# Second normalisation folded into centred weights and row factors; first residual added by TensorE

## The diff under test

- The first residual plus bias (`xb`) is added into the accumulation in `ps_u` by a matmul with the identity in two halves, ahead of the last group's projection; VectorE's addition to `y0` goes, and statistics and `g0` read `ps_u`.
- `x1`, the output of the second normalisation, isn't formed any more. TensorE transposes `z0`, its input. Weights are centred once in the setup (`centre` is the identity minus 1/F: `w1c` = centre @ W, `wac` = centre @ W @ a), which takes the mean out; the reciprocal deviation `rstd_x` is multiplied in per row later: into the 128 x 16 of both score terms (`sd_col`), into `wh` on its way out of PSUM (`scale_wh`, on VectorE where ScalarE copied before), and into `z0` where the last residual is added (`join`).
- The row of the second score term is now made by transposing `sd_col` broadcast over columns, where a matmul of 128x512 with `wa` broadcast made it.
- In the loop over row tiles, `neg_max` now stands ahead of `save_pT` in VectorE's list.

```diff
+        centre = sb("centre", [P, P])
+        w1c = sb("w1c", [P, F])
+        wac = sb("wac", [P, 2])
...
+            def rstd_of(done, w=slice(0, NT), dst=rstd_col):
...
-                rstd_of(i * 4 + 2)
-
-                act.wait_ge(shift_ready, i + 1)
-                for t in range(NT // 2, NT):
-                    ins = act.activation(x1[:, t, :], z0[:, t * P:(t + 1) * P], ACT.Identity,
-                                         bias=shift_col[:, t:t + 1], scale=rstd_col[:, t:t + 1])
-                ins.then_inc(x1_more, 1)
 
                 for half in range(NH):
                     s = slice(half * HALF, (half + 1) * HALF)
-                    act.wait_ge(x1T_ps, i * 2 + half + 1)
-                    act.activation(x1T[:, s], ps_u[:, s], ACT.Copy).then_inc(x1T_ready, 1)
-                act.wait_ge(wh_ps, i + 1)
-                act.activation(wh, ps[1][:], ACT.Copy).then_inc(wh_ready, 1)
-
-                act.wait_ge(s_ready, i + 1)
+                    act.wait_ge(z0T_ps, i * 2 + half + 1)
+                    act.activation(z0T[:, s], ps_u[:, s], ACT.Copy).then_inc(z0T_ready, 1)
+                rstd_of(i * 4 + 2, dst=rstd_x[:, :, 0])
+                act.wait_ge(sd_ready, i + 1)
...
+                pe.wait_ge(xb_ready, i * 2 + 1)
+                for half in range(NH):
+                    s = slice(half * HALF, (half + 1) * HALF)
+                    pe.matmul(ps_u[:, s], ident[:], xb[:, s], start=False, stop=False,
+                              skip_group_check=True)
                 project(len(GROUPS) - 1, 0)
                 project(len(GROUPS) - 1, 1)
...
-                    pe.wait_ge((x1_ready, x1_more)[half], i + 1)
+                    pe.wait_ge(z0_ready, i * 2 + half + 1)
                     for t in range(half * NT // 2, (half + 1) * NT // 2):
-                        mm = pe.transpose(ps_u[:, t * P:(t + 1) * P], x1[:, t, :], ident[:])
-                    mm.then_inc(x1T_ps, 1)
-                pe.wait_ge(wa_ready, 1)
+                        mm = pe.transpose(ps_u[:, t * P:(t + 1) * P], z0[:, t, :], ident[:])
+                    mm.then_inc(z0T_ps, 1)
+                pe.wait_ge(z0T_ready, i * 2 + 2)
+                for t in range(NT):
+                    mm = pe.matmul(ps_u[:, 2 * t:2 * t + 2], z0T[:, t * P:(t + 1) * P], wac[:],
+                                   start=True, stop=True)
+                mm.then_inc(sd_ps, 1)
                 if not last:
                     pe.wait_ge(v_ready, i + 2)
-                for half in range(NH):
-                    s = slice(half * HALF, (half + 1) * HALF)
-                    pe.wait_ge(x1T_ready, i * 2 + half + 1)
-                    pe.matmul(ps_rest[:, s], wa[:, 1:2].broadcast_to([P, P]), x1T[:, s],
-                              start=True, stop=True).then_inc(drow_ps, 1)
+                pe.wait_ge(sd_ready, i + 1)
                 for t in range(NT):
-                    mm = pe.matmul(ps_u[:, t:t + 1], x1T[:, t * P:(t + 1) * P], wa[:, 0:1],
-                                   start=True, stop=True)
-                mm.then_inc(s_ps, 1)
+                    mm = pe.transpose(ps_rest[:, t * P:(t + 1) * P],
+                                      sd_col[:, t, 1:2].broadcast_to([P, P]), ident[:])
+                mm.then_inc(drow_ps, 1)
                 if not last:
 
                     pe.wait_ge(lo_ready, i * 2 + 3)
                 for t in range(NT):
-                    mm = pe.matmul(ps[1][:, t * P:(t + 1) * P], x1T[:, t * P:(t + 1) * P], w1_nat[:],
+                    mm = pe.matmul(ps[1][:, t * P:(t + 1) * P], z0T[:, t * P:(t + 1) * P], w1c[:],
                                    start=True, stop=True)
                 mm.then_inc(wh_ps, 1)
...
+            pe.wait_ge(centred, 1)
+            pe.matmul(ps_small[:, 2 * P:3 * P], centre[:], w1_nat[:], start=True, stop=True
+                      ).then_inc(wa_ps, 1)
+            pe.wait_ge(wa_ready, 1)
+            pe.matmul(ps_sum[:, 0:2], centre[:], wa[:], start=True, stop=True).then_inc(wa_ps, 1)
+            pe.wait_ge(wa_ready, 3)
...
-                dve.wait_ge(xb_ready, i * 2 + 2)
                 for half in range(NH):
-                    s = slice(half * HALF, (half + 1) * HALF)
                     dve.wait_ge(o_ps, i * 2 + half + 1)
-                    step = mark(dve.tensor_tensor(y0[:, s], ps_u[:, s], xb[:, s], ALU.add))
-                    if half:
-                        take_stats(tiles(y0), HALF_TILES[0])
-                    else:
-                        first = step
-                        need(first)
-                need(step)
-                chain(take_stats(tiles(y0), HALF_TILES[1]))
+                    ins = take_stats(tiles(ps_u[:]), HALF_TILES[half])
+                chain(ins)
                 variance()
 
                 for t in range(NT):
-                    ins = dve.scalar_tensor_tensor(out=tiles(g0)[:, t, :], in0=tiles(y0)[:, t, :],
+                    ins = dve.scalar_tensor_tensor(out=tiles(g0)[:, t, :], in0=tiles(ps_u[:])[:, t, :],
                                                    scalar=mean[:, t:t + 1], in1=rows[:, 1, :],
                                                    op0=ALU.subtract, op1=ALU.mult)
                 chain(ins)
                 dve.wait_ge(rstd_ready, i * 4 + 1)
-                done = []
+                dve.wait_ge(xb_ready, i * 2 + 2)
                 for which in HALF_TILES:
                     for t in which:
-                        ins = dve.scalar_tensor_tensor(out=tiles(z0)[:, t, :], in0=tiles(g0)[:, t, :],
+                        ins = dve.scalar_tensor_tensor(out=z0[:, t, :], in0=tiles(g0)[:, t, :],
                                                        scalar=rstd_col[:, t:t + 1],
                                                        in1=tiles(x_beta)[:, t, :],
                                                        op0=ALU.mult, op1=ALU.add)
-                    done.append(mark(ins))
-                need(done[0])
-                take_stats(tiles(z0), HALF_TILES[0])
-                need(done[1])
-                chain(take_stats(tiles(z0), HALF_TILES[1]))
-                variance()
+                    ins.then_inc(z0_ready, 1)
+                for half in range(2):
+                    dve.wait_ge(z0_ready, i * 2 + half + 1)
+                    ins = take_stats(z0, HALF_TILES[half])
+                chain(ins)
+                variance(with_mean=False)
                 if not last:
                     low_parts(i + 1, (0,))
+                dve.wait_ge(sd_ps, i + 1)
                 dve.wait_ge(rstd_ready, i * 4 + 2)
-                dve.scalar_tensor_tensor(out=shift_col[:], in0=mean[:], scalar=-1.0, in1=rstd_col[:],
-                                         op0=ALU.mult, op1=ALU.mult).then_inc(shift_ready, 1)
-                normalise(tiles(z0), x1, HALF_TILES[0]).then_inc(x1_ready, 1)
-
+                dve.tensor_tensor(sd_col[:], ps_u[:, 0:2 * NT].rearrange("p (t c) -> p t c", c=2),
+                                  rstd_x[:].broadcast_to([P, NT, 2]), ALU.mult).then_inc(sd_ready, 1)
                 if not last:
                     low_parts(i + 1, (1,))
+
+                def scale_wh():
+                    dve.wait_ge(wh_ps, i + 1)
+                    dve.tensor_tensor(tiles(wh), tiles(ps[1][:]), rstd_x[:].broadcast_to([P, NT, F]),
+                                      ALU.mult).then_inc(wh_ready, 1)
...
-                        joined[n] = mark(dve.tensor_tensor(tiles(h1[:, b]), tiles(h1[:, b]),
-                                                           x1[:, 2 * n:2 * n + 2, :], ALU.add))
+                        for t in (2 * n, 2 * n + 1):
+                            ins = dve.scalar_tensor_tensor(
+                                out=tiles(h1)[:, t, :], in0=z0[:, t, :], scalar=rstd_x[:, t, :],
+                                in1=tiles(h1)[:, t, :], op0=ALU.mult, op1=ALU.add)
+                        joined[n] = mark(ins)
...
-                dve.wait_ge(s_ps, i + 1)
-                dve.tensor_copy(s_col[:], ps_u[:, 0:NT]).then_inc(s_ready, 1)
-                dve.wait_ge(s_ready, i + 1)
-                dve.wait_ge(drow_ps, i * 2 + 2)
+                dve.wait_ge(sd_ready, i + 1)
+                dve.wait_ge(drow_ps, i + 1)
                 row_maximum(0)
                 for t in range(NT):
                     if t + 1 < NT:
...
                     dve.wait_ge(max_ready, i * NT + t + 1)
                     step = mark(dve.scalar_tensor_tensor(
                         out=low_max[:, t:t + 1], in0=row_max[:, t:t + 1], scalar=-1.0,
-                        in1=s_col[:, t:t + 1], op0=ALU.mult, op1=ALU.subtract))
+                        in1=sd_col[:, t, 0:1], op0=ALU.mult, op1=ALU.subtract))
                     if t:
-                        save_pT(t - 1)
                         end("den", t - 1)
                     need(step)
                     dve.scalar_tensor_tensor(out=neg_max[:, t:t + 1], in0=low_max[:, t:t + 1],
```

(69 more changed lines are left out.)

## The program it belongs to

```python
def layernorm(x):                       # over the last axis
    m, v = mean(x), var(x)
    return (x - m) / sqrt(v + 1e-5)

def layer0(x, adj):                     # 4 heads, chunks of 128 keys
    scores = clip(q @ k.T / sqrt(32), -10, 10)
    scores = where(mask == 0, -10, scores)
    out = (softmax(scores) @ v) @ Wo.T + bo
    out = out + x                       # first residual: y0
    return (out - mu) * rsqrt(var + 1e-5) * gamma + beta

def layer1(h, adj):
    Wh = h @ W
    e = Wh @ a[:D] + (Wh @ a[D:]).T
    e = where(e > 0, e, 0.2 * e)
    e = where(adj > 0, e, -inf)
    return elu(softmax(e) @ Wh)

x = layernorm(x + layer0(x, adj))       # second normalisation, of z0; its result is x1
x = layernorm(x + layer1(x, adj))
```

## The kernel as it stood

| what | before |
|---|---|
| median of 3 runs | 1022.78 us (1020.46 to 1023.15) |
| the profiled execution, its span | 1021.95 us, 1020.0 us |
| PE busy | 854.2 us (84%) |
| DVE busy | 771.5 us (76%) |
| ACT busy | 622.4 us (61%) |
| chain that ended last | PE 58%, DVE 20%, ACT 11%, issue 7% |
| mean granted TensorE clock | 0.924 |

### Its profile

How to read it: one execution, slowest core, us unless ns; L and a number is a source line. 1 busy time by engine, 2 the same in 40 slices (tenths; PEclk the granted TensorE clock), 3 DMA queues, 4 the chain that set the end, 5 groups by cost and what they waited for, 6 DMA issues and landing times.

```text
span 1020.0 us, 17247 instructions
## 1 busy us (share of the span) xinstructions
PE 854.2 (84%) x6825; PEld 583.7 (57%) x6825; DVE 771.5 (76%) x1546; ACT 622.4 (61%) x932; POOL 57.4 (6%) x31
## 2 busy tenths in 40 slices
PE   4699778996799959998789977899779995999566
PEld 3345566465754748446674566646575474844465
DVE  3579757896588955989469984799748896598945
ACT  5474378823878158862588536883387815886066
POOL 3001000020000200002000010002000020000200
PEclk9599879998899979999699997999879998999878
DMA  8500430006100070002500034000610007000000
GB/s 247 124 2 1 101 86 11 12 20 138 30 11 12 22 165 1 11 12 58 129 12 11 1 92 95 12 12 10 141 37 12 12 22 166 1 12 12 1 1 21
DMA packets 32159, 47.77 MB, mean 47 GB/s; under 512 B 5456, under 2 KB 22864, under 8 KB 32080
## 3 DMA queue, kind: packets, MB, share of 16 engines
q1 hardware_dynamic: 31216, 46.48, 18.4%
q10 hardware_dynamic: 864, 0.20, 0.2%
HBM read 8.92 MB, written 4.19 MB: 13 GB/s over the span
## 4 chain that ended last, share of the span: by engine, by line
PE 58%; DVE 20%; ACT 11%; issue 7%; SPq 2%; DMA 1%; ACTq 0%; DVEq 0%
PE ps L557 10%; PE ps_rest L588 9%; PE ps_u L577 9%; PE ps L696 7%; PE ps_u L642 6%; ACT p_sb L451 5%; PE ps_u L706 5%; PE ps L627 5%; DVE p_sb L793 5%; DVE stats L816 3%; PE ps_rest L672 2%; SPq L269 2%; ACT p_sb L405 2%; DVE p_sb L917 2%; DVE p_sb L886 2%
## 5 line engine op out<-in xcount | busy, mean ns | idle before, releaser
L793 DVE SCALAR_TENSOR_TENSOR p_sb<-p_sb,clip_t 128x1024 f32<-128x1024 f32 x184 | 217.3, 1221 | 18.4 <-ACT p_sb L405 18.4
L405 ACT ACTIVATE p_sb<-ps 128x1024 f32<-128x1024 f32 x184 | 183.0, 1026 | 44.5 <-PE ps L557 43.5
L557 PE MATMUL ps<-q_st,k_st 128*128 128x512 f32 x512 | 162.6, 433 | 21.7 <-ACT p_sb L405 8.7
L557 PEld LDWEIGHTS ps<-q_st,k_st 128*128 128x128 f32 x512 | 86.0, 192 | 110.7 <-ACT p_sb L405 53.2
L696 PE MATMUL ps<-ident,p_sb 128*128 128x128 f32 x512 | 82.6, 313 | 64.6 <-ACT p_sb L451 39.6
L706 PE MATMUL ps_u<-u_sb,p_sb 128*128 128x128 f32 x1024 | 136.4, 291 | 0.0
L917 DVE COPY p_sb<-ps 128x512 f32<-128x512 f32 x64 | 44.3, 692 | 118.0 <-PE ps L696 118.0
L706 PEld LDWEIGHTS ps_u<-u_sb,p_sb 128*128 128x128 f32 x1024 | 131.9, 208 | 0.6
L588 PE MATMUL ps_rest<-p_sb,one_hot 128*32 128x256 f32 x1472 | 124.9, 383 | 0.0
L577 PE MATMUL ps_u<-p_sb,v_sb 128*32 128x512 f32 x736 | 122.4, 597 | 0.0
L394 ACT ACTIVATE u_sb<-ps_u 128x512 f32<-128x512 f32 x128 | 76.5, 598 | 67.2 <-PE ps_u L577 67.2
(11 more groups left out here) (101 smaller groups left out, 1118.4 us busy)
## 6 DMA issues: line engine op xcount, KB each, us to landing
q_st<-u_sb SPq DMA_DIRECT2D x128, 128.0 KB, 2.3
k_st<-u_sb SPq DMA_DIRECT2D x128, 128.0 KB, 2.4
x_sb<-in_x SPq DMA_DIRECT2D x8, 512.0 KB, 4.1
out_dram<-u_sb SPq DMA_DIRECT2D x16, 256.0 KB, 2.3
u_sb<-in_adj SPq DMA_DIRECT2D x4, 512.0 KB, 8.0
p_sb<-in_adj SPq DMA_DIRECT2D x4, 512.0 KB, 9.5
xT<-in_L_gnn_Wq SPq DMA_DIRECT2D x1, 64.0 KB, 4.5
xT<-in_L_gnn_Wk SPq DMA_DIRECT2D x1, 64.0 KB, 4.4
```

The source lines that it names most:

```text
L405: act.activation(slot(g), ps[g % 2][:], ACT.Exp, scale=SCALE).then_inc(exp_ready, 1)
L557: mm = pe.matmul(ps[g % 2][:, s], k_st[:, h, j * P:(j + 1) * P], q_st[:, h, s], start=True, stop=True)
L793: dve.scalar_tensor_tensor(out=slot(g), in0=slot(g), scalar=LO, in1=clip_t[:, j, :], op0=ALU.max, op1=ALU.min).then_inc(probs_ready, 1)
```

## Timing with the edit

New time over old: 0.9386, so faster.

The kernel with the change takes 958.69 us (median of 4 runs, 958.09 to 960.37), the kernel before beside it 1021.64 us: a ratio of 0.9386, 95% interval 0.9365 to 0.9406. The profiled execution took 958.36 us, its span 956.3 us against 1020.0.

A forecast was written before the change was run, and what follows sets the result against it. One chain through all engines between the two layers, once per batch, was taken to bound the kernel. 6.5 us for seven batches, 5 for the last, less 2 for setup: 45.5 + 5 - 2 = 48.5 us, so 974 us, range 960 to 990.

The forecast's parts named there:

- The chain up to the second turn_p: Between the layers: row maxima near 246.4 instead of 251.3 us, second turn_p near 253.4 instead of 260.62, 7.2 us in all.
- From there the loop is ScalarE's, about 3.3 us per row tile, and changes little: Row-tile loop behind the second turn_p: bound by ScalarE at about 3.3 us per row tile, with little change.
- The two ends: Last batch, with no next batch to fill TensorE: 5 us won; setup at the start: 2 us given back.
- The 3.75 us of broadcast matmuls become eight transposes of 1.0 us at full clock, hidden behind that low part: Score row ahead of the row maxima: 3.75 us becomes 1.0 us, hidden behind the second low part, put at 246.4 us.
- The identity matmuls: Projection: four added half-passes of 128x512 cost 1.85 us on the path, with no gap to hide them.
- The way to slower: Identity matmuls cost 15 us, at low clock 30; scaling of wh holds back turn_p; near 1035 us; slower 0.03.

## Looking back

### Why the prediction was wrong

The prediction named 974 us with a range from 960 to 990 us; the kernel took 958.69 us. The direction and the path on which the time is won were right; the forecast gain was too small by 15 us, mostly behind the second turn_p, where the prediction had priced no low clock.

**The main cause of the outcome** is that nothing waits any more for the output of the second normalisation: TensorE takes up z0 as soon as the next batch's values are done. With x1 formed and waited for again, all other parts of the change left in, the kernel took 1007.3 us: 48.6 of the 63 us were gone. Per batch that wait cost 3.1 us itself, and 3 us more through TensorE's clock, which from the transposes to the third turn_p (TensorE's transposition of the third row tile) was granted at 0.67 of full, and at 0.90 in the same steps of the kernel after. Over the whole change about half of the 8.0 us per batch is steps and waits (3.8 us, between the kernels before and after with TensorE's gaps filled in both by matmuls whose results nothing reads) and half the clock (4.3 us); the kernel before took 983.2 us, 39 us less, when idle TensorE was only given such matmuls.

**The chain up to the second turn_p: right.** The prediction put the first row maximum near 246.4 us and the second turn_p near 253.4 us, on the time axis of the batch shown. Set on the same axis (1.68 us of identity matmuls behind the old projection's end at 231.25) they came at 246.9 and 253.8 us. The removed wait, the scaled copy of wh off ScalarE's list and neg_max ahead of save_pT did what was said: each is seen in the trace, but the copy of wh, whose leaving takes 1.25 us between the first row maximum and the first turn_p, was undone by no run alone. The forecast of 6.5 us per batch for this part stands against 6.0 us in the mean of seven batches.

**"From there the loop is ScalarE's, about 3.3 us per row tile, and changes little": the step that failed.** It holds from the third row tile on (17.89 and 17.65 us to the end). But from the second to the third turn_p the kernel before took 4.98 us in the mean, not 3.3, and the kernel after 3.26. The chain of waits of the kernel before, in the last batch, had shown why (start, us, engine, tile and line; L696 is turn_p, L706 times_wh):

```profile
985.14 1.97 PE ps L696 x8
987.11 3.43 PE ps_u L706 x16
```

The first times_wh (16 matmuls) took 3.43 us there, at the low clock; at the high one it takes 1.80 on the chain of the kernel after:

```profile
924.82 1.80 PE ps_u L702 x16
```

I had allowed for the clock only as something that might still fall after the change, not as something that the kernel before pays beyond the second turn_p. That and the 0.2 us behind it are 2.0 us per batch, nearly 14 us over seven batches, less 3.2 us since the part up to there fell short: the 10.6 us by which seven periods (56.1 us) passed the 45.5 forecast.

**The two ends.** For the last batch 5 us were forecast and 2 us given back for the setup, 3 us together; measured were 8.0 us and 0.4 us given back, 7.6 together. The last batch wins at the same places as the others, the third turn_p 2.3 us sooner among them. The setup's products fell into a time in which TensorE waits for the stacked keys anyway: the fourth pair of score matmuls began at 42.62 us before and 43.46 after, and the first instruction of TensorE, which waits for the load of W, had started 1.0 us later (11.55 against 10.54 us). That only 0.4 us is left at the first projection's end, though the identity matmuls add 1.7 us ahead of it, is in part luck: from 30 to 55 us the granted clock was 0.73 in this execution and 0.57 in that of the kernel before, and in the four profiled kernels that share this setup and the identity matmuls the first projection ended anywhere from 109.7 to 112.5 us. 48.5 + 10.6 + 4.6 = 63.7 us, what the spans show.

**"The 3.75 us of broadcast matmuls become eight transposes of 1.0 us at full clock, hidden behind that low part": wrong, though the sum hid it.** The 3.75 us were themselves a low clock; with TensorE kept busy the same matmuls took 1.95 us. And the transposes took 1.94 us in the kernel after, at the low clock, and were not hidden. This part alone, put into the kernel before, made it slower: 1043.2 against 1023.9 us.

**The identity matmuls: their cost was right** (1.85 us forecast, 1.7 measured per batch). With VectorE's addition gone z0 was forecast 0.4 us later; on the same axis it came 0.2 us later. But in the first seven batches nothing waits for z0 in the kernel after, so taking the addition off VectorE brings nothing back there. With it back on VectorE the kernel after took 952.5 us, 6.2 us less, and not 7 x 1.7 = 12 us less, above all because the low clock then moved into the first turn_p's.

**The way to slower** was that the identity matmuls and the scaling of wh would eat the gain, to 1035 us. The identity matmuls cost 1.7 us per batch and not twice that, as they ran at the high clock; the scaling took 1.22 us on VectorE and ended ahead of the first turn_p (239.93 + 1.22 against 241.34 us), and held none back.

**The clock and the Trainium skill.** In the kernel before, filled, the granted clock of the stretch from the transposes to the third turn_p is 1.00 (the higher of its two levels, 2.4 GHz), where it is 0.71 without the fills, a mean over parts at 2.4 and at 1.2 GHz; what differs between the two is only what TensorE did in its gaps. By this the trace agrees with the Trainium skill, "TensorE: Matmul & The Clock Gate", section "What's actually happening", which says that the throttled state is the default and that activity releases it. And in the kernel after, the eight transposes of the score row take 1.94 us behind idle times of only 1.22 and 0.36 us, with 16 narrow products between the two. The Trainium skill, "TensorE: Matmul & The Clock Gate", section "A second HAM failure mode: psum-queue depth-cycling", tells of a kernel in which short idle times between groups of matmuls are enough to swing the clock between its two levels. This case's trace agrees in that short idle times are all that TensorE had there, but it doesn't show that they are the cause: with the 1.22 us filled down to 0.24 us the same transposes still took 1.47 to 1.94 us in six of the first seven batches, and the narrow products may count for as much.

### What to carry to other kernels

Where TensorE waits in a chain of small steps, price each of its steps behind the gap at both clocks, on both sides of the change, as far behind it as durations in the trace show the low one (here about 20 us). Here a wait that went took 3 us of low clock along; another stretch at the low clock stayed. Test by filling the gap with useless matmuls before anything is rewritten; here that alone gave 39 us, where the whole change gave 63, and showed that a 3.75 us step was a 1.95 us one. And judge the parts of a bundled change one by one: of this one, the fold, by which x1 is neither formed nor waited for (48.6 us), and the order of two steps on VectorE (15.7 us) carried the gain (each measured by undoing it alone; they share the clock, so they don't simply add), moving the residual to TensorE cost 6 us, and the turned score row cost 19 us when it was put into the kernel before alone.

### What the runs showed of the hardware that was not expected

- TensorE can be almost always busy and still stay slow. With the score row turned in the kernel before it was busy for 5.27 of 5.60 us with narrow products and transposes, at the lower level of the clock throughout (0.50): 16 products of two columns in 3.55 us that take 1.95 us at the high clock.
- A gap ahead of the second turn_p longer by some 0.4 us or more went with a low clock in the first times_wh: 3.6 us in four of the five batches with the old order of neg_max whose first turn_p was at the high clock, 1.95 us in six of seven such batches of the kernel after.
- The low stretch moves within one kernel. In one of eight batches of the kernel after the first turn_p took 1.91 us, in the others 1.09 or 1.10. With the addition on VectorE the score row ran at the high clock in five of eight batches (1.06 us), and the first two turn_p's behind it at the low one (1.97 us each).
- Statistics cost VectorE hardly more from PSUM than from SBUF: eight tiles 1.78 us from `ps_u`, 1.63 us from `z0`.
